# Queries from two fp16 products, bias rows added by VectorE and by a product, and a context load in two parts

### What does this kernel compute?

```python
x = x + self_attention(layernorm(x))          # one head of 128, biases b_q, b_k, b_v, b_out
# cross-attention, n = layernorm(x)
q = (n @ Wq).reshape(B, Nq, 16, 64).transpose(0, 2, 1, 3)
k = (context @ Wk).reshape(B, Nc, 16, 64).transpose(0, 2, 1, 3)
v = (context @ Wv).reshape(B, Nc, 16, 64).transpose(0, 2, 1, 3)
attn = softmax(q @ k.T * 64 ** -0.5)
x = x + (attn @ v).reshape(B, Nq, 1024) @ Wo + bo
x = x + chosen_rows_block(layernorm(x))       # top 31 of 256 rows by a router, attention and FFN on them
```

### What was edited?

- The queries: x in fp16 as two parts (1/64 of it, and the rest), G in fp16 as a high and a low part after a scaling by a power of two taken from its maximum (steps `gmax`, `gtop`, `gsplit`, one for each half of the heads). Two products per head in place of three; the scale is undone where the queries are read from PSUM, with `qscale`.
- The bias row of the self-attention (`crow`) is added by VectorE when the values are read from PSUM, where ScalarE copied them; the output bias `xbo` is added by a product of a row of ones, 2 for each batch. Both were additions to X by GpSimd.
- The large context load of 123 rows is two loads, of 112 and 11 rows.
- In the start, products for G come earlier in the order, the first maxima use one pair of banks in place of two, and the filling products are placed anew. Semaphores of short steps inside VectorE and GpSimd are shared.

```diff
+EVEN_ROWS = KP // 16 * 16
...
-    out += [("sigma", 0)]
+    out += [("gm", 0, 0), ("gm", 0, 1), ("gmax", 0), ("sigma", 0), ("gtop", 0)]
     split = context_of(0)
-    out += [first[6], ("more_consts",), ("ctx_scale", 0), first[7], first[8]] + split[:3] + turns[:2]
-    out += [first[9], split[3], ("load_ctx", 1), ("gm", 0, 0), first[10], ("gm", 0, 1), ("keys", 0), ("q", 0, 0)]
-    out += maximum(0, 0) + maximum(0, 1) + maximum(0, 2) + maximum(0, 3) + turns[2:3]
-    out += [("placemax", 0, 0, 2)] + turns[3:] + [("gm", 1, 0), ("gm", 1, 1), ("q", 0, 1)]
+    out += [first[6], ("more_consts",), ("ctx_scale", 0), first[7], first[8]] + split[:2]
+    out += [("gsplit", 0), split[2]] + turns[:2] + [("gm", 1, 0), ("gm", 1, 1)]
+    out += [first[9], split[3], ("load_ctx", 1), first[10], ("keys", 0), ("gmax", 1), ("q", 0, 0)]
+    out += maximum(0, 0)[:2] + [("gtop", 1)] + maximum(0, 0)[2:] + maximum(0, 1) + maximum(0, 2) + maximum(0, 3) + turns[2:3]
+    out += [("placemax", 0, 0, 2)] + turns[3:] + [("gsplit", 1), ("q", 0, 1)]
...
-        X2T = sb("X2T", [P, 2, 2, S], BF16)
-        G = sb("G", [P, 2, H, DC], BF16)
+        X2T = sb("X2T", [P, 2, 2, S], F16)
+        G = sb("G", [P, 2, H, DC], F16)
...
                     elif k == "diff":
                         w.wait_ge(sg("relu"), i - 1)
-                    elif i > 2 * T + 1:
+                    else:
                         w.wait_ge(sg("fold"), i - 1)
...
                     for j in range(2):
-                        for n, (wh, x) in enumerate(((0, 0), (0, 1), (1, 0))):
-                            m = pe.matmul(PS[0:DC, kb, j * S:(j + 1) * S], G[:, wh, 2 * hp + j, :],
-                                          X2T[:, x, b % 2, :], start=(n == 0), stop=(n == 2))
+                        for part in range(2):
+                            m = pe.matmul(PS[0:DC, kb, j * S:(j + 1) * S], G[:, part, 2 * hp + j, :],
+                                          X2T[:, part, b % 2, :], start=(part == 0), stop=(part == 1))
                     m.then_inc(sg("q_mm"), 1)
...
+                        if qd == 0:
+                            w.wait_ge(sg("in_xbo"), 16)
+                            pe.matmul(PS[:, kb, t * D:(t + 1) * D], ones[0:1, :], xbo[0:1, :], start=True, stop=False)
                         for c in range(QC):
                             m = pe.matmul(PS[:, kb, t * D:(t + 1) * D], UT[:, t, c, :], M[:, qd * QC + c, :],
-                                          start=(c == 0), stop=(c == QC - 1))
+                                          start=(c == 0 and qd > 0), stop=(c == QC - 1))
                     m.then_inc(sg("pj_mm"), 1)
...
+                elif k == "gtop":
+                    q, = s.a
+                    w.wait_ge(sg("gmx"), q + 1)
+                    kb = bank_free(s)
+                    pe.transpose(PS[:, kb, 0:P], gmx[:, q:q + 1].to_broadcast([P, P]),
+                                 ident[:, :]).then_inc(sg("gt_mm"), 1)
...
-                        if q == 1:
-                            w.wait_ge(sg("fold"), 2 * T)
...
                     b, hp = s.a
+                    half = 2 * hp // HP
                     w.wait_ge(sg("q_mm"), i)
                     if b >= 1:
                         w.wait_ge(sg("st"), (b - 1) * TILES + (hp + 1) * KT)
+                    w.wait_ge(sg("q_scale"), half + 1 if b == 0 else b + 2)
                     act.activation(AH[0:DC, hp * W2:(hp + 1) * W2], PS[0:DC, bank_of(s), :], ACT.Copy,
-                                   scale=KEEP).then_inc(sg("q_hi"), 1)
+                                   scale=qscale[0:DC, 1, b % 4, half:half + 1]).then_inc(sg("q_hi"), 1)
...
-                elif k == "sa_v":
-                    w.wait_ge(sg("sa_v_mm"), i)
-                    w.wait_ge(sg("sa_o_mm"), i - 1)
-                    act.activation(vp[:, :, :], PS[:, bank_of(s), 0:T * D].rearrange("p (t d) -> p t d", d=D),
-                                   ACT.Copy).then_inc(sg("sa_vp"), 1)
...
                 elif k == "sa_f":
                     b, = s.a
                     w.wait_ge(sg("sa_f_mm"), i)
-                    w.wait_ge(sg("sigma"), b + 1)
                     act.activation(X2T[:, 0, b % 2, :], PS[:, bank_of(s), 0:S], ACT.Copy,
-                                   scale=u_scale[:, b % 4:b % 4 + 1]).then_inc(sg("x2_hi"), 1)
-                elif k == "gm" and s.a[1] < 2:
-                    q, even = s.a
-                    w.wait_ge(sg("g_mm"), 2 * q + even + 1)
-                    g = PS[:, GM_BANKS[q][even], :].rearrange("p (h c) -> p h c", c=P)[:, :, 0:DC]
-                    act.activation(G2[:, 0, even, 4 * q:4 * q + 4, :], g, ACT.Copy,
-                                   scale=DH ** -0.5).then_inc(sg("g_hi"), 1)
+                                   scale=REST).then_inc(sg("x2_hi"), 1)
+                elif k == "gsplit":
+                    q, = s.a
+                    w.wait_ge(sg("g_scale"), q + 1)
+                    for even in range(2):
+                        g = PS[:, GM_BANKS[q][even], :].rearrange("p (h c) -> p h c", c=P)[:, :, 0:DC]
+                        act.activation(G2[:, 0, even, 4 * q:4 * q + 4, :], g, ACT.Copy,
+                                       scale=gkeep[:, q:q + 1]).then_inc(sg("g_hi"), 1)
                 elif k == "trig":
...
+            def scale_queries(b, halves):
+
+                j = b % 4
+                w.wait_ge(sg("sigma"), b + 1)
+                w.wait_ge(sg("g_scale"), halves.stop)
+                dve.tensor_scalar(qscale[:, 0, j, halves], gback[:, halves], u_scale[:, j:j + 1], None, ALU.mult)
+                dve.tensor_scalar(qscale[:, 1, j, halves], gback[:, halves], u_scale[:, j:j + 1], KEEP, ALU.mult,
+                                  ALU.mult).then_inc(sg("q_scale"), 1)
 
...
-                    o, b0 = over[:, i % 2, :, :], base_bank(b, ht)
-                    dve.tensor_tensor_reduce(out=o, in0=o, in1=PS[:, b0:b0 + 2, 0:NKEY], scale=1.0, scalar=LEAST, op0=ALU.add,
+                    o = over[:, i % 2, :, :]
+                    dve.tensor_tensor_reduce(out=o, in0=o, in1=PS[:, 0:2, 0:NKEY], scale=1.0, scalar=LEAST, op0=ALU.add,
...
-                    dve.tensor_tensor(AL[:, cs], PS[0:DC, bank_of(s), :], AH[0:DC, cs],
-                                      ALU.subtract).then_inc(sg("q_lo"), 1)
+                    half = 2 * hp // HP
+                    dve.scalar_tensor_tensor(out=AL[:, cs], in0=PS[0:DC, bank_of(s), :],
+                                             scalar=qscale[0:DC, 0, b % 4, half:half + 1], in1=AH[0:DC, cs],
+                                             op0=ALU.mult, op1=ALU.subtract).then_inc(sg("q_lo"), 1)
...
-                    w.wait_ge(sg("bo_added"), b + 1)
...
+                    if b >= 1:
+                        scale_queries(b, slice(0, 2))
...
+                elif k == "sa_v":
+                    w.wait_ge(sg("sa_v_mm"), i)
+                    w.wait_ge(sg("sa_o_mm"), i - 1)
+                    w.wait_ge(sg("crow"), 1)
+                    dve.tensor_tensor(vp[:, :, :], PS[:, bank_of(s), 0:T * D].rearrange("p (t d) -> p t d", d=D),
+                                      crow[:, :].rearrange("p (o d) -> p o d", o=1).to_broadcast([P, T, D]),
+                                      ALU.add).then_inc(sg("sa_vp"), 1)
...
-                    w.wait_ge(sg("sa_xc"), i)
...
-                    dve.scalar_tensor_tensor(out=X2T[:, 1, b % 2, :], in0=PS[:, bank_of(s), 0:S],
-                                             scalar=u_scale[:, b % 4:b % 4 + 1],
-                                             in1=X2T[:, 0, b % 2, :], op0=ALU.mult,
-                                             op1=ALU.subtract).then_inc(sg("x2_lo"), 1)
+                    dve.scalar_tensor_tensor(out=X2T[:, 1, b % 2, :], in0=X2T[:, 0, b % 2, :], scalar=-KEEP / REST,
+                                             in1=PS[:, bank_of(s), 0:S], op0=ALU.mult,
+                                             op1=ALU.add).then_inc(sg("x2_lo"), 1)
...
                     even, bank = part % 2, GM_BANKS[q][part]
-                    js = slice(4 * q, 4 * q + 4)
-                    if part < 2:
-                        w.wait_ge(sg("g_hi"), 2 * q + even + 1)
-                        g = PS[:, bank, :].rearrange("p (h c) -> p h c", c=P)[:, :, 0:DC]
-                        dve.scalar_tensor_tensor(out=G2[:, 1, even, js, :], in0=g, scalar=DH ** -0.5,
-                                                 in1=G2[:, 0, even, js, :], op0=ALU.mult,
-                                                 op1=ALU.subtract).then_inc(sg("g_lo"), 1)
-                    else:
+                    if part > 1:
                         w.wait_ge(sg("m_mm"), 2 * q + even + 1)
                         c0 = (2 * q + even) * QC
                         dve.tensor_copy(M[:, c0:c0 + QC, :], PS[:, bank, 0:QC * P].rearrange(
                             "p (c d) -> p c d", d=P)).then_inc(sg("m_done"), 1)
+                elif k == "gmax":
+                    q, = s.a
```

(104 more changed lines are left out.)

84 lines of the change are left out of this document (37 added, 47 removed).

### What does the profiler show before the change?

The page is one execution under the profiler, slowest core; times in us unless marked ns, Lnnn a source line. Parts: engine busy times, 40 slices in busy tenths (PEclk is TensorE's granted clock), DMA queues, the critical chain, the costliest instruction groups (busy, mean ns, idle before and its releaser), DMA issues. The chain is left out here.

```text
span 2324.5 us, 58430 instructions
## 1 busy us (share of the span) xinstructions
PE 2142.2 (92%) x22343; PEld 1578.5 (68%) x22343; DVE 1757.7 (76%) x3664; ACT 1847.1 (79%) x3141; POOL 1945.1 (84%) x1175
## 2 busy tenths in 40 slices
PE   7899999999989899999999899999998899989998
PEld 4677676767766666676766666667676676667765
DVE  5777778787877877778777887777877778776765
ACT  5888887888886788887888778888887788778872
POOL 3798888989887888888988788888898888888992
PEclk9999999999999999999999999999999999999999
DMA  2110000000000000000000000000000000000000
GB/s 71 39 36 12 2 2 12 2 13 1 13 1 2 12 2 12 2 11 12 2 12 2 2 12 2 12 2 21 2 2 12 2 12 2 1 2 9 4 2 10
DMA packets 16980, 22.23 MB, mean 10 GB/s; under 512 B 5232, under 2 KB 14592, under 8 KB 16704
## 3 DMA queue, kind: packets, MB, share of 16 engines
q1 hardware_dynamic: 15600, 18.30, 2.5%
q10 hardware_dynamic: 1104, 0.20, 0.1%
HBM read 16.27 MB, written 2.10 MB: 8 GB/s over the span
## 5 line engine op out<-in xcount | busy, mean ns | idle before, releaser
L1429 POOL TENSOR_TENSOR EL<-PF,EH 124x1024 f16<-124x1024 f32 x828 | 1763.0, 2150 | 245.1 <-PE PS L536 83.1
L831 ACT ACTIVATE PF<-PS 124x512 f32<-124x512 f32 x1664 | 977.2, 601 | 252.1 <-PE PS L518 246.1
L534 PE MATMUL PS<-Ch,EH 123*128 123x97 f16 (+1 forms) x6656 | 767.1, 207 | 74.0 <-POOL EL L1429 59.2
L534 PEld LDWEIGHTS PS<-Ch,EH 123*128 123x128 f16 (+1 forms) x6656 | 608.8, 98 | 241.2 <-issue 124.6
L996 DVE TENSOR_SCALAR_CACHE_REDUCE EH<-PF 124x1024 f16<-124x1024 f32 x621 | 747.0, 1209 | 24.4 <-ACT PF L831 24.3
L536 PE MATMUL PS<-Cl,EL 123*128 123x97 f16 (+1 forms) x6656 | 763.7, 207 | 0.0
L1019 DVE CUSTOM_DVE_ANT_1 over<-over,PS 128x806 f32<-128x806 f32 x512 | 506.8, 990 | 272.5 <-ACT over L853 136.2
L536 PEld LDWEIGHTS PS<-Cl,EL 123*128 123x128 f16 (+1 forms) x6656 | 598.0, 98 | 168.5 <-issue 1.7
L517 PE MATMUL PS<-AH,ChT 97*124 97x512 f16 x1664 | 646.1, 388 | 26.3 <-ACT PF L831 24.7
L518 PE MATMUL PS<-AL,ClT 96*124 96x512 f16 x1664 | 633.7, 381 | 0.0
L853 ACT ACTIVATE over<-PS 128x806 f32<-128x806 f32 x512 | 431.6, 843 | 40.0 <-PE PS L557 18.9
(11 more groups left out here) (222 smaller groups left out, 1816.3 us busy)
## 6 DMA issues: line engine op xcount, KB each, us to landing
Cf<-in_ctx SPq DMA_DIRECT2D x16, 599.6 KB
X<-in_x SPq DMA_DIRECT2D x16, 128.0 KB, 2.4
out_x<-X SPq DMA_DIRECT2D x16, 128.0 KB, 1.7
msk<-in_attention_mask SPq DMA_DIRECT2D x4, 256.0 KB, 4.4
AH<-mh SPq DMA_DIRECT2D x63, 2.0 KB
xWqT<-in_xWqT SPq DMA_DIRECT2D x2, 256.0 KB, 7.4
xWo<-in_xWo SPq DMA_DIRECT2D x2, 256.0 KB, 4.0
fw<-in_fw SPq DMA_DIRECT2D x2, 256.0 KB, 3.3
```

The costliest lines, as they stand in the source:

```text
L534: pe.matmul(PS[:, 6, u0:u0 + DC + 1], EH[0:kr, r, qs], Ch[j][0:kr, t, :], start=(t == 0 and q == 0), stop=False, skip_group_check=True)
L831: act.activation(PF[:, n % PRING, :], PS[0:KP, 4 + n % 2, :], ACT.Exp).then_inc(sg("ex"), 1)
L1429: pool.tensor_tensor(EL[:, r - 1:r + 1, :], PF[:, f - 1:f + 1, :], EH[:, r - 1:r + 1, :], ALU.subtract).then_inc(sg("lo_pool"), 1)
```

### How long did it take before?

| | before |
|---|---|
| time, median of 3 runs | 2325.37 us (2325.31 to 2327.92) |
| the profiled execution's own time | 2325.73 us |
| its span | 2324.5 us |
| TensorE busy | 2142.2 us (92%) |
| GpSimd busy | 1945.1 us (84%) |
| ScalarE busy | 1847.1 us (79%) |
| VectorE busy | 1757.7 us (76%) |
| granted TensorE clock, mean | 0.994 |

### What was expected?

The prediction took TensorE, busy 92% of the span, as the bound in the steady stretches, GpSimd next. Its terms: 2325.4 - 27.7 + 4.2 - 6 + 4 - 2 = 2298 us; it predicted 2297 us, range 2283 to 2310 us.

### Did it help?

The kernel needs nearly the same time, 0.19% less.

| | before | after |
|---|---|---|
| time, median of 20 runs each | 2327.56 us (2325.31 to 2328.69) | 2321.74 us (2318.79 to 2327.79) |
| ratio, 95% interval | | 0.9981 (0.9975 to 0.9988) |
| span of the profiled execution | 2324.5 us | 2323.5 us |
| TensorE busy | 2142.2 us | 2154.8 us |
| GpSimd busy | 1945.1 us | 1916.2 us |

The kernel is 0.19% faster, 5.8 us by the medians, where a gain of 28 us, from 2325.4 to 2297 us, was forecast. They are used here for where the time lies; what a part is worth is taken from the medians.

What follows compares the result with a forecast made beforehand.

Steps and rivals of the forecast that it cites:

- The removed query product is worth 27.7 us, all on the path: Queries on TensorE: one of three products per query half goes, 256 of 768 at 0.108 us, saving 27.7 us in full.
- The bias products cost 4.2 us: Output bias on TensorE: 32 added one-row fp32 products at 0.13 us each, adding 4.2 us.
- Without its additions GpSimd gives back 6 us: GpSimd loses 64 bias additions (13.9 and 14.3 us); of TensorE's 59.2 us waiting for it, 6 us come back.
- A faster TensorE meets the other engines, 4 us: TensorE meets ScalarE's exponentials and GpSimd's remainders sooner, which takes back perhaps 4 us.
- The start gains 2 us: Start: a two-part context load may land earlier, G's new scale adds about 2 us to VectorE; 2 us gained, least certain.
- the unlikely case: Freed TensorE time all becomes waits on ScalarE and GpSimd, and the start costs some 6 us: 2331 us; chance slower 0.02.

### Why was the prediction wrong?

The forecast was 2297 us (its terms add up to 2298); the changed kernel takes 2321.7 us against 2327.6 before, so 24.7 us are missing. **The main cause of the missing gain is the bias product with a single row.** With that product taken over 128 rows, all else alike, the kernel takes 2306.3 us, 15.4 us less. 11.2 of these are the row count itself (0.70 us a steady batch, times 16); the other 4 go with the start and the granted clock. With the output bias back on GpSimd and no bias product it takes 2313.7 us.

- *The removed query product is worth 27.7 us, all on the path.* Its work was right: taken out alone, it shortens TensorE's work by 1.74 us in each of 16 batches, 27.8 us. "All on the path" was wrong: the time fell by 17.0 us only. The time that starts of matmuls are held back in a batch rose from 14.03 to 14.71 us, 0.42 of these 0.68 us ahead of the products that need GpSimd's low parts.
- *The bias products cost 4.2 us.* This is the step that failed most. They were counted as 32 at 0.13 us, the busy time of their neighbours. They are 64 instructions, as every fp32 product is issued twice; of a kind with their neighbours they would hold TensorE for 0.11 us each, about 7 us in all. With one row they hold it for 0.21 us on average, and the overlap at both edges is lost too: the weight load of the one-row pair starts 0.14 us after the 123-row product ahead has started (0.01 us where the pair has 128 rows), and the weight load behind the pair starts only with its own product. With 128 rows the batch is 0.70 us shorter. The Trainium skill, "TensorEngine Tiling (Array Packing)", Key Properties, says that changing the tiling mode drains TensorE. The trace fits that if a one-row product counts as another mode than one of 123 or 128 rows, which no run here shows by itself: the weight load behind the one-row pair starts with its product at 397.02 us, while over 128 rows it runs ahead of it.
- *Without its additions GpSimd gives back 6 us.* Too small. Left out of the kernel before, its four additions of 0.46 us a batch save 14.9 us. The forecast took 6 of the 59.2 us that TensorE waits for GpSimd, and no row gave it that size; GpSimd's side work delays the low parts that TensorE waits for. In the changed kernel the output bias' share of that saving shows (waits for GpSimd 50.9 us, and 61.9 with that bias back on GpSimd), and the one-row product more than spends it: a steady batch with the output bias on GpSimd is 0.17 us shorter, and the kernel, start and clock included, 8.0 us faster. The share of the other addition does not show: with the output bias on GpSimd a batch of the changed kernel takes 134.95 us, and one of the kernel before with only the query product taken out 134.96 us.
- *A faster TensorE meets the other engines, 4 us.* The mechanism was named and is real, but for the query product alone it is 11 us (27.8 less 17.0). Without GpSimd's additions the query product is still worth only 19.1 us, so they are not what takes the rest back.
- *The start gains 2 us.* It costs: with the start as in the kernel before, and the context still loaded in two parts, the kernel is 5.9 us faster. The forecast had named a cost of some 6 us for the longer chain and the fewer banks, but only as the unlikely case. The context is there earlier, by 11.5 us in place of 16.6, and with the rest of the start as before the first scores come at 37.3 us in place of 41.9; by the first scores of batch 1 nothing of that is left (185.4 and 185.5 us, against 193.0 in the changed kernel). The Trainium skill, "DMA: Bandwidth & Descriptors", Why a DMA increments its semaphore by 16 and not by 1, has a DMA use the largest number of engines up to 16 that divides the slowest dimension of both of its sides; an estimate by that rule is 3 for 123 rows and 16 for 112. The trace agrees with the direction, 11.5 in place of 16.6 us; no row here shows the number of engines. What the new start adds: the scale of G puts steps on VectorE ahead of the first of the maxima (0.8 us), one pair of banks makes each of the first maxima wait for the one before (2.06 us apart in place of 1.45), and in the profiled execution the granted clock averaged 0.60 of full speed between 30 and 50 us, so mostly the lower level of 1.2 GHz and not 2.4; TensorE was busy for 15.2 of these 20 us, and had been idle for 1.23 us just ahead of 34.32 us.
- *The clock, for which the forecast had no term.* The changed kernel ran at 0.990 of full clock or less in 19 of 20 runs, the kernel before at 0.992 to 0.995. At 0.993 the two differ by 10 us (one run against three), so about 4 us of the missing gain go with it. It overlaps with the start and with the 15.4 us above, as the longest stretch at the lower clock in its profiled execution lies in the start (0.50 of full speed from 35 to 50 us).

The sum from measured parts, made after the fact: 17.0 us for the query product and 17.1 for GpSimd's additions (without both the kernel before is 34.1 us faster), against 15.4 for the single row, about 7 for the bias products as such (0.45 us of work a batch) and 5.9 for the start. That leaves about 6 us gained; 5.8 were measured. So close a match is luck, as the parts overlap in the clock. In a steady batch they do not close: 1.06 us for the query product and 1.30 for the additions, less 0.70 for the single row and 0.45 for the bias products, would be 1.21 us, and the batch is 0.90 us shorter (136.02 to 135.12), so 0.3 us a batch, 5 us in 16, is spent elsewhere.

What stays open is where. VectorE is the suspect: it is busy for 41.6 us longer, 19.5 of them for the first of the two small steps of `qscale` (17 times, 1.15 us each); the queries' low part takes 747 in place of 687 ns with its scale, the high part on ScalarE 682 in place of 593, and VectorE also adds the values' bias. TensorE's waits for the maxima grew from 8.4 to 18.6 us, while those for VectorE's update of X after the self-attention (15.5 to 11.1) and ahead of the output projection (15.5 to 9.0) shrank. Which of them comes from which part was not tried, nor was how much of the start's 5.9 us is order and how much is clock.

### What carries over to other kernels?

A one-row product for adding a bias is not small beside 128-row products (0.70 us a batch for two of them here): keep the row count equal to that of its neighbours, with a constant of 1/128 where need be, and count fp32 products as two instructions. Where several engines are nearly level, do not count what is taken off the first in full, and look at the second as well: here, with TensorE busy 92%, GpSimd 84% and the others 79 and 76%, 27.8 us of TensorE's work were worth 17.0 us, and 28.2 us of side work on GpSimd 14.9 us. At a start, a step that lands earlier is worth only what is left of it at the first steady batch; measure there.

### What did the runs show of the hardware that was not expected?

- An fp32 product of 128 columns with one row holds TensorE for 0.21 us per instruction, mean of a pair, between products of other row counts; with 128 rows 0.11 us. The first product behind it starts together with its own weight load.
- Fewer rows did not make a product cheaper: the bias products of a batch took 0.45 us of work over 128 rows and 0.79 us over one, waits beside them not counted.
- A load of 123 rows of 4,992 bytes, issued at 3.1 us, kept the maximum over the context waiting until 16.56 us; as 112 and 11 rows it let that maximum start at 11.3 to 11.7 us in four executions.
- With a scale read from memory ScalarE's copy of 96x512 took 682 in place of 593 ns. VectorE's subtraction took 747 in place of 687 ns when it became an instruction that also multiplies by such a scale.
